# A linear attention's query-key products on one engine, and its sum over key images in PSUM

## The diff under test

All qk products are made on VectorE: in one piece for images 0 to 2, in two pieces (the first and the second half of the key images) from image 3 on. GpSimd makes none. The scores of the first piece wait for the first piece only. The num products are made in the same two pieces, the second qk piece between them. The tree of adds is gone: every key image's num product is transposed by TensorE into the same PSUM region, accumulating, 2 (i + 1) transposes for image i (72 in all) where there were 2 (16 in all). Waits are counted in pieces instead.

```diff
@@ -45,7 +45,7 @@
 BANK_SC = 6
 
 WARM_MATMULS = 16
-VECTOR_SHARE = 3
+SPLIT_FROM = 3
 STEPS = B + 12
 
 
@@ -332,17 +331,13 @@
         block = ctx.enter_context(nc.Block())
         rows_y_v = rows_y.rearrange("(c p t) d -> c p t d", c=TOP_K, p=P)
 
-        def on_vector(i):
-
-            return (i + 1) // VECTOR_SHARE
-
-        def vector_shares(n):
-
-            return sum(on_vector(i) > 0 for i in range(n))
-
-        def nums(n):
-
-            return sum(1 + i.bit_length() for i in range(n))
+        def halves(i):
+
+            return ((0, i + 1),) if i < SPLIT_FROM else ((0, (i + 1) // 2), ((i + 1) // 2, i + 1))
+
+        def pieces(n):
+
+            return sum(len(halves(i)) for i in range(n))
 
         def run_step(step, *stages):
 
@@ -442,15 +437,6 @@
                     pool.wait_ge(xrow_done, 2 * (i - 1))
                 pool.tensor_tensor(rs2[:, i % 2, :], ve2[:, i % 2, :], CF[:, C_HALF:C_HALF + T], ALU.pow).then_inc(rs2_done, 1)
 
-            def products(i):
-
-                pool.wait_ge(lqk_read, 2 * (i + 1))
-                if i >= 2:
-                    pool.wait_ge(sc_done, i - 1)
-                a = on_vector(i)
-                pool.tensor_tensor(qk[:, i % 2, a:i + 1, :], kT[:, a:i + 1, :],
-                                   qT[:, i % 2, :].unsqueeze(1).broadcast_to([P, i + 1 - a, N]), ALU.mult).then_inc(qk_done, 1)
-
             def scatter(i, t):
 
                 pool.wait_ge(slot_done, i + 1)
@@ -464,7 +450,7 @@
                                             oob_is_err=False).then_inc(scattered, 16)
 
             for step in range(STEPS):
-                run_step(step, (scatter, 9, 0), (scatter, 9, 1), (rstd_lin, 2), (rstd_ffn, 6), (products, 3))
+                run_step(step, (scatter, 9, 0), (scatter, 9, 1), (rstd_lin, 2), (rstd_ffn, 6))
 
 
             last_row = pool.to_reg(TOP_K * TOKENS - 1)
@@ -524,9 +510,7 @@
             def lin_qk(i):
                 act.wait_ge(lqk_done, i + 1)
                 if i >= 2:
-                    act.wait_ge(qk_done, i - 1)
-                if vector_shares(max(i - 1, 0)) > 0:
-                    act.wait_ge(qkv_done, vector_shares(i - 1))
+                    act.wait_ge(qk_done, pieces(i - 1))
                 act.activation(qT[:, i % 2, :], ps_qk[:, 0, :], ACT.Relu, bias=VEC[:, V_QB:V_QB + 1]).then_inc(lqk_read, 1)
                 act.activation(kT[:, i, :], ps_qk[:, 1, :], ACT.Relu, bias=VEC[:, V_KB:V_KB + 1]).then_inc(lqk_read, 1)
 
@@ -659,13 +643,10 @@
 
             def lin_scores(i, share):
 
-                first, end = ((0, on_vector(i)), (on_vector(i), i + 1))[share]
-                if first == end:
+                if share >= len(halves(i)):
                     return
-                if share == 0:
-                    pe.wait_ge(qkv_done, vector_shares(i + 1))
-                else:
-                    pe.wait_ge(qk_done, i + 1)
+                first, end = halves(i)[share]
+                pe.wait_ge(qk_done, pieces(i) + share + 1)
                 if i >= 1:
                     pe.wait_ge(sco_done, i)
                 for j in range(first, end):
@@ -673,14 +654,19 @@
                     for t in range(T):
                         last = pe.matmul(ps_sc[:, j, t * H:(t + 1) * H], qk[:, i % 2, j, t * P:(t + 1) * P], heads,
                                          start=True, stop=True)
-                if share == 1:
+                if end == i + 1:
                     last.then_inc(sc_done, 1)
 
             def lin_out_turn(i):
-                pe.wait_ge(num_done, nums(i + 1))
+
                 bank_free(BANK_AT, aT_read, i + 1)
-                for t in range(T):
-                    last = pe.transpose(ps_aT[:, t * P:(t + 1) * P], num[:, i % 2, 0, t * P:(t + 1) * P], ident)
+                for share, (first, end) in enumerate(halves(i)):
+                    pe.wait_ge(num_done, pieces(i) + share + 1)
+                    for t in range(T):
+                        for j in range(first, end):
+                            last = pe.matmul(ps_aT[:, t * P:(t + 1) * P], num[:, i % 2, j, t * P:(t + 1) * P], ident,
+                                             start=(j == 0 and t == 0), stop=(j == i), is_transpose=True,
+                                             skip_group_check=True)
                 last.then_inc(aT_done, 1)
 
             def lin_out(i):
@@ -854,15 +840,17 @@
                     dv.tensor_scalar(xn[:, i % 2, t, :], t1[:, i, t, :], mv1[:, i % 2, t, 0:1],
                                      rs1[:, i % 2, t:t + 1], ALU.subtract, ALU.mult).then_inc(xn_done, 1)
 
-            def lin_products(i):
-
-                a = on_vector(i)
-                if a > 0:
-                    dv.wait_ge(lqk_read, 2 * (i + 1))
+            def lin_products(i, share):
+
+                if share >= len(halves(i)):
+                    return
+                first, end = halves(i)[share]
+                dv.wait_ge(lqk_read, 2 * (i + 1))
+                if i >= 2:
                     dv.wait_ge(sc_done, i - 1)
-                    dv.tensor_tensor(qk[:, i % 2, 0:a, :], kT[:, 0:a, :],
-                                     qT[:, i % 2, :].unsqueeze(1).broadcast_to([P, a, N]), ALU.mult)\
-                      .then_inc(qkv_done, 1)
+                dv.tensor_tensor(qk[:, i % 2, first:end, :], kT[:, first:end, :],
+                                 qT[:, i % 2, :].unsqueeze(1).broadcast_to([P, end - first, N]), ALU.mult)\
+                  .then_inc(qk_done, 1)
 
             def lin_sum(i):
 
@@ -879,36 +867,28 @@
                 dv.reciprocal(dinv[:, i % 2, :], denm[:, i % 2, :]).then_inc(dinv_done, 1)
 
             def lin_weights(i):
+
                 dv.wait_ge(dinv_done, i + 1)
                 if i >= 2:
-                    dv.wait_ge(num_done, nums(i - 1))
+                    dv.wait_ge(num_done, pieces(i - 1))
                 dv.tensor_tensor(sco[:, i % 2, 0:i + 1, :], ps_sc[:, 0:i + 1, :],
                                  dinv[:, i % 2, :].unsqueeze(1).broadcast_to([P, i + 1, T * H]),
                                  ALU.mult).then_inc(sco_done, 1)
 
-            def lin_values(i):
-
+            def lin_values(i, share):
+
+                if share >= len(halves(i)):
+                    return
+                first, end = halves(i)[share]
+                m, b = end - first, i % 2
                 dv.wait_ge(sco_done, i + 1)
                 dv.wait_ge(lv_read, i + 1)
                 if i >= 2:
                     dv.wait_ge(aT_done, i - 1)
-                m, b = i + 1, i % 2
-                w = sco[:, b, 0:m, :].rearrange("p j g -> p (j g)").unsqueeze(2).broadcast_to([P, m * T * H, D])
-                dv.tensor_tensor(num[:, b, 0:m, :].rearrange("p j (g d) -> p (j g) d", d=D),
-                                 vt[:, 0:m, :].rearrange("p j (g d) -> p (j g) d", d=D), w, ALU.mult)\
+                w = sco[:, b, first:end, :].rearrange("p j g -> p (j g)").unsqueeze(2).broadcast_to([P, m * T * H, D])
+                dv.tensor_tensor(num[:, b, first:end, :].rearrange("p j (g d) -> p (j g) d", d=D),
+                                 vt[:, first:end, :].rearrange("p j (g d) -> p (j g) d", d=D), w, ALU.mult)\
                   .then_inc(num_done, 1)
-
-            def lin_fold(i, level):
-
-                m = i + 1
-                for _ in range(level):
-                    m -= m // 2
-                half = m // 2
-                if half > 0:
-                    b = i % 2
-                    dv.wait_ge(num_done, nums(i) + 1 + level)
-                    dv.tensor_tensor(num[:, b, 0:half, :], num[:, b, 0:half, :], num[:, b, m - half:m, :], ALU.add)\
-                      .then_inc(num_done, 1)
 
             def lin_add(i):
 
@@ -1018,13 +998,13 @@
                       .then_inc(slot_done, 1)
 
             for step in range(STEPS):
-                run_step(step, (route_mask, 12), (lin_add, 10), (route_hits, 12), (conv_add, 6), (lin_fold, 9, 1), (lin_stats, 6),
+                run_step(step, (route_mask, 12), (lin_add, 10), (route_hits, 12), (conv_add, 6), (lin_stats, 6),
                          (conv_inverse, 5), (route_stats, 10), (route_sum, 12), (route_seen, 12, 0), (lin_moments, 6),
                          (conv_scale, 5), (route_moments, 10), (route_seen, 12, 1), (lin_eps, 6), (route_first, 12),
-                         (lin_fold, 9, 2), (lin_sum, 8), (route_eps, 10), (lin_floor, 8), (route_weights, 12),
-                         (lin_inverse, 8), (lin_norm, 6), (lin_weights, 8), (route_base, 12), (lin_products, 7),
-                         (route_where, 12), (lin_values, 8), (conv_max, 4), (route_slots, 12), (route_top, 11),
-                         (route_norm, 10), (route_index, 11), (lin_fold, 8, 0))
+                         (lin_sum, 8), (route_eps, 10), (lin_floor, 8), (route_weights, 12),
+                         (lin_inverse, 8), (lin_norm, 6), (lin_weights, 8), (route_base, 12), (lin_products, 7, 0),
```

(3 more changed lines are left out.)

## The program it belongs to

```python
def _L1_attn_ref(query, ...):
    L, N, E = query.shape        # 8 images, 256 tokens, 128 channels
    H, d = 8, E // 8
    q = relu(query @ q_w.T + q_b); k = relu(query @ k_w.T + k_b); v = query @ v_w.T + v_b
    q, k, v = (split_heads(q), split_heads(k), split_heads(v))
    theta = pi / 2 * arange(1, L + 1) / L
    q_ = concatenate([q * sin(theta), q * cos(theta)], axis=-1)
    k_ = concatenate([k * sin(theta), k * cos(theta)], axis=-1)
    kv_cum = cumsum(einsum('nld,nlm->nldm', k_, v), axis=1)
    qkv = einsum('nld,nldm->nlm', q_, kv_cum)
    denom = maximum(einsum('nld,nld->nl', q_, cumsum(k_, axis=1)), EPS)
    return (qkv / denom[..., None]) merged over heads @ out_w.T + out_b
```

## The kernel as it stood

| What | Value |
|---|---|
| Median of 3 runs | 213.79 us (211.46 to 215.93) |
| The profiled execution's own time | 211.68 us |
| Its span | 209.7 us |
| TensorE busy / weight loads | 158.4 / 144.1 us |
| VectorE busy | 140.3 us |
| GpSimd busy | 98.0 us |
| ScalarE busy | 69.3 us |
| qk products on GpSimd (8) | 16.5 us |
| qk products on VectorE (6) | 12.9 us |
| num products on VectorE (8) | 12.4 us |
| scores, 144 matmul passes | 24.4 us |

### Its profile

The page is one execution under the profiler, slowest core; times in us unless marked ns, Lnnn a source line. Parts: engine busy times, 40 slices in busy tenths (PEclk is TensorE's granted clock), DMA queues, the critical chain, the costliest instruction groups (busy, mean ns, idle before and its releaser), DMA issues.

```text
span 209.7 us, 4101 instructions
## 1 busy us (share of the span) xinstructions
PE 158.4 (76%) x1101; PEld 144.1 (69%) x1101; DVE 140.3 (67%) x524; ACT 69.3 (33%) x202; POOL 98.0 (47%) x102
## 2 busy tenths in 40 slices
PE   0979999999879979599263206899999999995000
PEld 0757899999769879498152204799999999994000
DVE  0636767799999597997975730376767676663064
ACT  2267775636420312202111300444444444340000
POOL 0001334416064738744687772056676667567100
PEclk9999999999975585855555555999999999999555
DMA  5899400000000001000011171423333333110386
GB/s 132 197 253 394 178 3 0 0 3 0 5 0 25 26 3 40 14 25 25 25 51 44 63 154 49 105 67 89 90 79 93 79 99 85 47 52 13 102 258 241
DMA packets 15476, 16.81 MB, mean 80 GB/s; under 512 B 3083, under 2 KB 14032, under 8 KB 15198
## 3 DMA queue, kind: packets, MB, share of 16 engines
q1 hardware_dynamic: 12606, 12.05, 20.1%
q0 software_dynamic: 2272, 4.24, 6.4%
q10 hardware_dynamic: 576, 0.27, 0.7%
HBM read 10.66 MB, written 6.33 MB: 81 GB/s over the span
## 4 chain that ended last, share of the span: by engine, by line
PE 55%; DVE 15%; issue 10%; DMA 7%; POOL 6%; SPq 2%; ACT 2%; POOLq 0%; DVEq 0%
PE ps L742 16%; PE ps L674 9%; PE ps L751 9%; DVE qk L863 3%; PE ps L632 3%; POOL rows_x L462 3%; DMA y<-rows_y 3%; PE ps L612 2%; PE ps L733 2%; PE ps L656 2%; PE ps L649 2%; PE ps L650 1%; DVE xrow L941 1%; PE ps L597 1%; PE ps L598 1%
## 5 line engine op out<-in xcount | busy, mean ns | idle before, releaser
L474 POOL DMA_INDIRECT rows_y<-yb,xb x39 | 37.8, 970 | 29.1 <-DVE yb L1073 29.1
L462 POOL DMA_INDIRECT rows_x<-xrow,slot x32 | 31.8, 994 | 22.0 <-DVE slot L1017 14.3
L742 PE MATMUL ps<-xbT,WB 128*128 128x128 f32 x312 | 41.2, 275 | 0.2 <-DVE WB L1063 0.2
L742 PEld LDWEIGHTS ps<-xbT,WB 128*128 128x128 f32 x312 | 37.9, 192 | 0.5 <-DVE hid L1056 0.5
L1056 DVE TENSOR_TENSOR hid<-gate,ps 128x256 f32<-128x256 f32 x39 | 16.4, 421 | 27.7 <-ACT gate L574 25.1
L674 PEld LDWEIGHTS ps<-CF,qk 128*128 128x128 f32 x144 | 24.8, 264 | 4.3 <-DVE qk L863 3.8
L674 PE MATMUL ps<-CF,qk 128*128 128x8 f32 x144 | 24.4, 306 | 3.4 <-DVE qk L863 3.4
L751 PE MATMUL ps<-W,hid 128*128 x156 | 25.7, 287 | 1.3 <-DVE yb L1073 1.2
L574 ACT ACTIVATE gate<-ps 128x256 f32<-128x256 f32 x39 | 15.0, 384 | 24.6 <-PE ps L742 24.6
L751 PEld LDWEIGHTS ps<-W,hid 128*128 128x128 f32 x156 | 20.4, 190 | 2.2 <-issue 1.9
L437 POOL TENSOR_TENSOR rs<-ve,CF 128x2 f32<-128x2 f32 x8 | 5.6, 701 | 34.6 <-DVE ve L847 31.5
(11 more groups left out here) (124 smaller groups left out, 300.5 us busy)
## 6 DMA issues: line engine op xcount, KB each, us to landing
xb<-rows_x SPq DMA_DIRECT2D x39, 65.0 KB, 1.9
W<-in_w SPq DMA_DIRECT2D x1, 2048.0 KB, 10.1
y<-rows_y SPq DMA_DIRECT2D x8, 192.0 KB, 4.7
X<-in_x_ch SPq DMA_DIRECT2D x8, 128.0 KB, 3.2
XT<-in_x_tok SPq DMA_DIRECT2D x8, 128.0 KB, 3.6
W<-in_w SPq DMA_DIRECT2D x1, 1024.0 KB, 12.1
out_tok<-y SPq DMA_DIRECT2D x4, 192.0 KB, 3.5
rows_y<-yb,xb POOLq DMA_INDIRECT x39, 2.3
```

The lines of the kernel that those rows point to most:

```text
L462: pool.indirect_dma_start(rows_x, bass.IndirectOffsetOnAxis(ap=slot[:, g:g + 1], axis=0), xrow[:, i * T + t, c, :], None, bounds_check=DUM ...
L474: pool.indirect_dma_start(rows_y, bass.IndirectOffsetOnAxis(ap=xb[:, n, DEST_COL:ROW].bitcast(I32), axis=0), yb[:, n, :], None, bounds_che ...
L742: last = pe.matmul(ps_gu[s % 2][:, k * P:(k + 1) * P], WB[:, s % 2, k * P:(k + 1) * P], xbT[:, s % 3, :], start=True, stop=True)
```

## Forecast, written ahead of the run

VectorE (45 to 60 us) and TensorE (60 to 75 us) were taken to set the pipeline's pace; about 4 gained, 1.4 and 3.6 lost, 4.5 to 5.5 from the clock: net 4.5 us, 209.3 us, between 203.5 and 215.

## On the chip

The kernel now needs 4.2% less time.

The kernel after takes 204.3 us (median of 10 runs, 202.21 to 207.49), the kernel before 213.85 us (median of 10, 211.46 to 216.94). The ratio is 0.958, with a 95% interval of 0.952 to 0.964: 9 us of 213.85 (the medians differ by 9.55 us). The ratio compares fast executions with fast ones, since executions of either kernel fall into a fast and a slightly slower state. The profiled execution of the kernel after took 205.87 us, a little over its median, and that of the kernel before 211.68 us, a little under its median; the spans are 204.0 us and 209.7 us, so the traces show less than the whole gain.

A forecast was written before the change was run, and what follows sets the result against it.

The forecast's parts named there:

- the transposes: 56 more on TensorE, 44 for the last four images: 10.6 us late and 1.4 us early, late ones on the path.
- the clock: TensorE's gaps close, so about a quarter of the following 37 us runs at full clock, not 0.55: 4.5 to 5.5 us.
- 4 us gained in two steps: Where VectorE sets the pace: per step some 1 us of adds and 1 us of slowed products saved, about 4 us.
- 1.4 lost early: Extra TensorE transposes for the earlier images, at the full clock, cost 1.4 us.
- 3.6 lost late: Last four images: 10.6 us of extra transposes against three TensorE waits of 2.3 us regained, 3.6 us net loss.
- both engines' products stretched: GpSimd's products and VectorE's share ran at the same time and slowed each other; some 1 us per step.
- three waits of TensorE: From 60 us on, TensorE would no longer stand before scores: three times 2.3 us regained.
- The folds: The adding tree, 9.9 us of VectorE, goes: some 1 us gained in each of two steps where VectorE sets the pace.
- The two pieces: At the last image the first half of VectorE's products comes after 1.2 us, so TensorE need not wait its 2.32 us.
- The other side: Clock stays at half after 58 us, added transposes delay the router's logits by 2 to 3 us: about 217 us.

## Review

### Why the prediction was right, and where it was wrong

The prediction was 209.3 us, between 203.5 and 215, with faster by over 2% as the likeliest; measured were 204.3 us and a ratio of 0.958. The direction and the range held; the gain was twice what was forecast (9 against 4.5 us). That the time stayed inside the range is in part luck: a large cost that was set far too high (the transposes, 12 us) and a gain set too high (the clock, 4.5 to 5.5 us) partly offset each other. The terms as written (4 us gained in two steps, 1.4 lost early, 3.6 lost late, 4.5 to 5.5 gained by the clock) give 3.5 to 4.5 us, and the forecast took the upper end.

**The main cause: GpSimd's products stopped VectorE, and they are gone.** Before, GpSimd made three quarters of the query-key products and VectorE one quarter. They did not run side by side. At the last image GpSimd's product ran from 84.27 to 87.69 us, and VectorE's 512 columns, which take 0.68 us alone, took 3.79 us and ended at 88.23 us. At each of the last four images VectorE's share started after GpSimd's and ended 0.28 to 0.55 us after it; the four took 12.1 us instead of about 2.5 us. After, VectorE makes all the products in 11.6 us; before, it was busy 12.9 us with its share and GpSimd 16.5 us with the rest. With these products moved to VectorE, in two pieces, and the tree of adds kept, the kernel took 206.95 us, and 6.8 of the 7.2 us by which the pipeline became shorter were there. Two more runs isolate the cause. With all of the change in place and GpSimd's old products added back into a tile that nobody reads, the kernel took 215.82 us, 1.018 of before (1.009 to 1.027): a result that nobody reads cost the whole gain and more. With memsets of like total time there instead, it took 203.7 us, 0.961. So it is neither GpSimd's busy time nor its place in the chain, but what its product does to VectorE. The Trainium skill ("SBUF — State Buffer", "Who interferes with whom") calls it an exclusive lock on the pair of SBUF ports that the two engines share; by that rule the trace agrees, VectorE's product ended 0.54 us after GpSimd's at the last image before, and 1.07 us after the idle one.

**The step "both engines' products stretched" was about right in size and wrong in its form.** One engine's product waits while the other's runs, and it is the one that starts second. Beside VectorE's products GpSimd's 1,536 columns took 3.42 us and, with VectorE's larger pieces, 3.44 us; but 512 columns of GpSimd, 1.27 us alone, took 1.51 us where VectorE's product had started 0.04 us earlier, and 1.80 and 2.04 us behind VectorE's larger pieces in the kernel with the idle products. The forecast credited the change with 2 us of stretched products in two steps and with three waits of TensorE of 2.3 us in later ones, 9 us together. VectorE in fact lost 9.6 us over the last four images, and moving the products alone gave 7.6 us by the medians (214.51 - 206.95) and 6.8 us in the traces. The three waits are not in the trace of before, though: TensorE stood 1.06 and 2.32 us before scores, and 3.5 us in all from 60 to 97 us; after, it stood 4.4 us there. The block reaches other instructions of VectorE too: with the tree of adds gone but GpSimd's products kept, two norms that take 0.60 us took 3.80 us, and a value product of 1.21 us took 2.85 us.

**The transposes were the term sized worst: predicted 10.6 us late and 1.4 us early, 12 us in all; measured about 1.4 us.** Without the extra transposes and without the tree (the rest of the sum left out), the kernel took 202.95 us against 204.3 us, a difference that the interval does not set apart from zero and that it bounds at about 5 us; the pipeline was 1.4 us shorter. Their price was read a little high: TensorE's weight loads for the sum grew from 2.0 us (16 transposes) to 9.9 us (72), 7.9 us more, since part of them ran at the full clock. What was mis-sized most is how much of that is on the path: 1.4 of 7.9 us showed in the pipeline's length. Why the rest did not, no run shows; that other engines' work between them and the scores covers it is argued only. The 1.4 us are net of what the clock gave back.

**The folds: predicted about 2 us in the two steps where VectorE sets the pace; measured 1.9 us, and only once the products were moved.** With the sum in PSUM alone (no tree, the transposes in its place, GpSimd's products kept), the kernel took 213.75 us, ratio 1.0035 (0.998 to 1.009). Once the products were moved, dropping the tree (with no extra transposes, so the rest of the sum was left out) made the pipeline 88.52 us long instead of 90.40 us. So the size was right once GpSimd's block was gone. As long as it stood, taking 9.9 us of adds from VectorE for 56 transposes brought nothing, and part of the time that VectorE won went into other instructions held by GpSimd's products; no run took the adds away alone there. In the steps up to image 5, in two of which the forecast had 4 us for folds and products together, the pipeline became 1.9 us shorter.

**The clock: predicted 4.5 to 5.5 us from a quarter of 37 us at the full clock; it came, and hardly paid.** TensorE's gaps before 60 us closed (busy 15.00 of 15 us instead of 12.72), the granted clock from 60 to 75 us was 0.91 instead of 0.55, from 60 to 97 us 0.77 instead of 0.59, and the scores of image 5 took 2.74 us instead of 5.13 us. But with the products alone the clock was 0.59 over the same 37 us, as before, and the pipeline was only 0.4 us longer than with the whole change. In the step from image 5 to 6 it was 1.1 us longer (12.1 against 11.0 us), in the next 0.4 us shorter (10.2 against 10.5 us). These differences hold the folds and the transposes too, so the clock's own share is not isolated. Two other kernels had a higher clock than before from 60 to 75 us without any gain: 0.77 with the sum in PSUM alone (213.75 us) and 0.89 with the idle products (215.82 us). What TensorE won it spent waiting: GpSimd does its row scatters ahead of the power for the next norm; VectorE waited 2.32 us for it and TensorE 2.67 us. That gap need not be why the clock fell at 72 us: with one piece for every image TensorE had no gap from 40 us on, and the clock fell at 64.5 us even so.

**The two pieces** had been credited with letting TensorE start after 1.2 us. With one piece for every image the kernel took 205.53 us, 0.958 of before. TensorE's own list reaches the scores at 83.76 us, after the whole product of 2,048 columns has ended at 83.16 us.

**The other side.** Slower, near 217 us, was to come from a clock that stays low and transposes that delay the router's logits in the tail. The clock did not stay low, and the stretch from the last image's products to the last slot computation became 2.1 us shorter, not longer.

Together: the part of the forecast about GpSimd's products (9 us) came out as 6.8 us (traces) to 7.6 us (medians), and the rest, which the forecast had as a loss of about 5 us (2 us of folds and 5 us of clock against 12 us of transposes), came out between 0.4 us (traces) and 2.7 us (medians) of gain. That difference is the miss.

What stays open: the traces, of one execution each, show 7.2 us less in the pipeline, where the timed runs show 9; the rest lies between executions and was not traced. How much the clock gives back to the transposes was read from these traces too, and no run held the clock fixed. The 6.8 us with the products alone are from one trace too; its four runs spread from 204.54 to 209.77 us, so the 7.6 us by the medians is rough.

### What to carry to other kernels

Splitting an elementwise product of SBUF operands between VectorE and GpSimd can be worse than giving VectorE all of it: look in the timeline for a VectorE instruction that ends just after a GpSimd one, longer by about GpSimd's remaining time (or the reverse, where VectorE started first), and price the work at VectorE's undisturbed rate. Test it by putting the suspected work back with its result unused, and beside that a control that occupies the engine for the same time without reading. Before counting a faster engine or a higher clock as gain, look at what stands next in the in-order lists of the others: here part of it went to a norm queued behind scatters. And before counting a wait as regained, find it in the trace: one wait of 2.32 us was seen and three were counted. Before charging work to the path, take it out in a run: 7.9 us more of transposes cost about 1.4 us.

### What the runs showed of the hardware

- Of VectorE's and GpSimd's float32 products the one that starts second waits. VectorE's 512 columns took 2.72 to 3.79 us instead of 0.68 us behind GpSimd's, and GpSimd's 512 columns 1.80 us instead of 1.27 us behind VectorE's, which had started 0.02 us earlier.
- Not only products with two SBUF operands were held. A VectorE tensor_scalar from SBUF to SBUF with one tensor input (the norm, 128x128 in float32) waited as well: two of them took 3.80 us instead of 0.60 us beside a GpSimd product, and all 16 took 8.4 us with the idle products against 4.8 us in the kernel after.
- GpSimd wrote memsets of 650 float32 columns in 0.64 us each (0.73 us at most) while VectorE's products of two operands kept their 0.95 and 1.22 us. The norms did not all stay free: two took 1.00 us instead of 0.60 us beside a memset at image 0, and all 16 took 5.3 us against 4.8 us in the kernel after.
- GpSimd's float32 product takes 2.2 ns a column (3.42 us for 1,536), VectorE's 1.1 ns (2.28 us for 2,048).
- Accumulating float32 transposes cost no more than plain ones: ten in a row loaded in 1.08 us at the full clock (0.11 us each), four plain ones in 0.47 us in the kernel before (0.12 us each).
